# Spare products of TensorE at three waits of an adaLN block, and rounding engines chosen job by job

## The chip, the cores and the metric

The kernel runs as one program on the 8 cores of one Trainium2 chip. Cores 0 to 3 are one die, 4 to 7 the other. The metric is the device time in microseconds of the slowest core. An engine here is TensorE (PE, and PEld for its weight loads), VectorE (DVE), ScalarE (ACT), GpSimd (POOL) or SyncE (SP, which only issues DMAs). Each runs its own list of instructions in order, and they wait for one another through semaphores.

## The reference

```python
mod = silu(c) @ wmod                        # c: 2 x 512, wmod: 512 x 3072, six rows of 512 for each batch
sa, ca, ga, sb, cb, gb = ...                # ga and gb kept at least 0.25 from zero, with their sign
h = layernorm(x) * (1 + ca) + sa            # x: 2 x 2048 x 512
q, k, v = h @ q_w.T + q_b, h @ k_w.T + k_b, h @ v_w.T + v_b        # 16 heads of 32
qp, kp = elu(q) + 1, elu(k) + 1
kv = einsum('bhsd,bhse->bhde', kp, v)       # one 32 x 32 matrix for each head, over all 2048 rows
z  = einsum('bhsd,bhd->bhs', qp, kp.sum(2))
x = x + ga * ((qp @ kv / (z + 1e-6)) @ o_w.T + o_b)
h = layernorm(x) * (1 + cb) + sb
gate, up = h @ lut[gate_idx].T, h @ lut[up_idx].T                  # 1376 outputs, a table of 16 values
x = x + gb * ((silu(gate) * up) @ lut[down_idx].T)
```

## The kernel before

**Who does what.** A batch has 2048 rows and four cores. Each core needs the keys and values of all 2048 rows of its batch, but only 512 rows of its own for queries, output and feed-forward. So it goes through 4 groups (g) of 512 rows, its own last. A group has 4 tiles (t) of 128 rows; T = 4g + t counts the tiles, 0 to 15. Products in two halves (fp16 high and low) are three matmuls of 512 columns (`three`, L972 to L974).

**A group's rows.** VectorE takes the statistics (`stat_rows`, L622), GpSimd turns them into scale and shift (L376 to L379) and writes the normalized rows (L389), TensorE transposes them (`xT`, L1036), ScalarE rounds them to the high half (`h_hi`, L431). The low half is the difference. For groups 1 to 3 TensorE makes it: `rest` (L1043) adds minus the high half to the bank, and ScalarE copies the bank (`h_rest`, L436). For group 0 VectorE subtracts directly (`h_lo`, L629). `TURN_AT` and `REST_AT` say in which tile of the group before each of the four chunks is turned and rested: for groups 2 and 3 the chunks 0 to 3 are rested in tiles (1, early), (1, late), (2, early), (2, late) of the group before; for group 1 in (1, late), (2, early), (2, late), (3, early).

**A tile T.** TensorE: `key(T)`, its bias (L1064), the rest and transposes due, one product for the modulation rows (`small_use`), `value(T)`, `key_values(T - 1)` (L1078), in the last group also `query(t)`. ScalarE: Relu and Exp of the keys (`k_acts`, L443 and L445), copies, decode up to `ACT_TILE[2T]`, `v_copy`, more copies, in the last group `q_acts`, decode up to `ACT_TILE[2T + 1]`. VectorE: `kp_tile` (L794), in the last group `qp_sum`, decode up to `DVE_TILE[2T]`, `small_use`, statistics of the group after the next, decode up to `DVE_TILE[2T + 1]`. `key(T)` waits for kp of tile T - 2, `key_values(T)` for kp and v of tile T.

**The bank `small`.** One bank holds in turn 22 modulation and bias products; each waits until the one before has been read (`free`, `small_read`). Tile 3's is the value bias, which VectorE reads in `value_bias` (L803); tile 4's is the first of `ga` (L985).

**Decode.** The feed-forward weights come as codes of 4 bits. 17 jobs u (11 of gate and up, 6 of down, mostly 2048 numbers for each partition) make them in fp16 high and low halves. ScalarE makes 8 leaves for a job (L492) and then the job's high half (`high_part`, L473); it counts 9 places for each job, place 9u + 4 being the high part of job u - 1. VectorE counts 5 steps for each job: masks of job u + 1 (L664, four), two takes (L670), the low part of job u - 1 (`low_part`, L706), two takes, one take. The decode is not done in one piece: written lists (`DVE_PRE`, `DVE_TILE`, `DVE_CHAIN`, `DVE_FFN`, and the same for ACT) say up to which step or place each engine has to have come at each point of its other work. DVE step 5u + 1 needs leaf 4 of job u, step 5u + 3 all 8.

**Before the tiles** VectorE's order is: decode to `DVE_PRE[0]`, statistics of group 0, decode to [1], `1 + ca`, half of the rows of group 0, decode to [2] and [3] around the bound and scale of W_K, decode to [4], the low halves of W_K (L653) and of group 0, decode to [5], the scale of W_V, decode to [6], W_V, decode to [7], the key bias, statistics of group 1, decode to [8].

**Behind tile 15** (`DVE_CHAIN`, `ACT_CHAIN`): VectorE makes the mean's operand (L908, L911), decodes to `DVE_CHAIN[0]` and then to [1], and waits for z. TensorE transposes the operand (L1136), ScalarE copies it (L557); TensorE makes z (L1143), ScalarE copies it (L560), VectorE takes the reciprocal (L920). Meanwhile TensorE multiplies the mean by `o_w` (L1150). Then come the spread of the reciprocal to the heads (L1157), VectorE's scaling of the queries (L929), the output products (L1163), and the second norm tile by tile: VectorE (L936 to L940), GpSimd (L401 to L404), TensorE's transposes (L1168). ScalarE and VectorE make its two halves (L567, L944, L946), and `gate_up(0)` starts with the first chunk of them.

**Feed-forward.** For j = 0 to 10: gate and up products (24 matmuls), from j = 2 on the down products of j - 2 (12 matmuls). Silu is ScalarE's (L584), the product VectorE's (L954), its halves ScalarE's (L576) and GpSimd's (L409).

## Time and profile before

| | us |
|---|---|
| median of 3 runs (range) | 332.24 (330.76 to 332.71) |
| the profiled execution, whole | 332.42 |
| span of its slowest core (core 6); all cores | 330.6; 328.3 to 330.6 |
| busy in it: PE, DVE, ACT, POOL | 262.4, 268.4, 255.2, 75.2 |
| TensorE's first product with rows of group 1 (L1036) | at 73.08 |
| end of the last `key_values` | at 201.92 |
| first gate product | at 237.99 |
| end of the last down product | at 326.4 |

A row of the page's groups, and of the view of groups, reads: line, engine, operation, what is written from what, shapes, count, then busy us and mean ns of one, then the engine's idle time ahead of them and who ended it. A timeline row has the start, the time from there to the end, the instructions (x their number, if several of a kind were merged), and in brackets the idle time ahead. TensorE's matmuls overlap: the pace is read from their starts. The granted clock is a share of 2.4 GHz; 0.50 is 1.2 GHz.

### The profile page before, as it was taken

What the parts mean: (1) busy time and instruction counts of PE and PEld (TensorE: products, weight loads), DVE (VectorE), ACT (ScalarE), POOL (GpSimd) and SP (SyncE); (2) the same over time, 40 slices, a digit from 0 to 9 for tenths busy, and PEclk for the clock granted to TensorE, in tenths of its full rate; (3) what the DMA queues carried; (4) which work ended last, traced back from release to release, by engine and by line L of the source; (5) the groups of instructions that cost most, each with busy time, mean ns of one, the idle gap of its engine ahead of it and who ended that gap; (6) DMA issues with size and microseconds to landing.
All of it is one profiled execution on the core that took longest, in us unless ns stands there. A gap on an engine that the chain in (4) does not pass through costs nothing.

```text
span 330.6 us, 4382 instructions; the slowest of 8 cores (328.3 to 330.6 us)
## 1 busy us (share of the span) xinstructions
PE 262.4 (79%) x1636; PEld 120.6 (36%) x1636; DVE 268.4 (81%) x363; ACT 255.2 (77%) x300; POOL 75.2 (23%) x86
## 2 busy tenths in 40 slices
PE   0404759319952999999999994989499999999994
PEld 0202513115410454454544442334244444444451
DVE  2399989959999999719989986688599997999725
ACT  5798968569999999989999996700399959896620
POOL 4044000270077000960000000006301212150423
PEclk9999878758985899999999999699879999999999
DMA  5999970004000000082000000000000000000003
GB/s 149 329 252 323 324 229 1 0 2 141 2 0 1 2 0 2 3 241 95 16 2 14 0 19 0 0 2 6 0 0 1 2 0 0 3 0 0 2 0 127
DMA packets 11269, 18.92 MB, mean 57 GB/s; under 512 B 1040, under 2 KB 3184, under 8 KB 11248
## 3 DMA queue, kind: packets, MB, share of 16 engines
q1 hardware_dynamic: 11248, 18.64, 18.5%
q8 instruction: 13, 0.21, 0.3%
q14 instruction: 8, 0.07, 0.1%
HBM read 17.59 MB, written 1.05 MB: 56 GB/s over the span
## 4 chain that ended last, share of the span: by engine, by line
PE 59%; DVE 18%; ACT 9%; DMA 6%; issue 3%; POOL 3%; SPq 1%; DVEq 0%; ACTq 0%; POOLq 0%
PE bank L972 16%; PE bank L973 15%; PE bank L974 15%; DVE leaves L670 7%; DMA index_ring<-in_gu 6%; ACT leaves L492 5%; PE bank L1163 3%; PE bank L985 2%; DVE w_split L653 2%; PE bank L1150 2%; DVE stats L622 1%; PE bank L1078 1%; PE bank L1036 1%; ACT w_split L459 1%; DVE ffn_words L706 1%
## 5 line engine op out<-in xcount | busy, mean ns | idle before, releaser
L492 ACT ACTIVATE leaves<-bit_masks,lut_s,lut_step 128x1024 f32<-128x1024 uint8 (+2 forms) x136 | 153.9, 1194 | 3.8 <-DVE bit_masks L664 3.0
L670 DVE COPY_PREDICATED leaves<-bit_masks,leaves 128x2048 f32<-128x2048 uint8 (+2 forms) x68 | 126.0, 1852 | 5.1 <-ACT leaves L492 3.7
L972 PE MATMUL bank<-w_split,h_all 128*128 128x512 f16 x128 | 50.9, 397 | 5.8 <-ACT h_all L436 3.4
L973 PE MATMUL bank<-w_split,h_all 128*128 128x512 f16 x128 | 50.8, 397 | 0.0
L974 PE MATMUL bank<-w_split,h_all 128*128 128x512 f16 x128 | 50.6, 395 | 0.0
L972 PE MATMUL bank<-h_all,ffn_words 128*128 128x512 f16 (+1 forms) x88 | 34.6, 393 | 1.9 <-DVE h_all L946 1.9
L973 PE MATMUL bank<-h_all,ffn_words 128*128 128x512 f16 (+1 forms) x88 | 34.4, 391 | 0.0
L974 PE MATMUL bank<-h_all,ffn_words 128*128 128x512 f16 (+1 forms) x88 | 34.4, 390 | 0.0
L409 POOL TENSOR_TENSOR w_split<-w_split 128x512 f16<-128x512 f32 (+1 forms) x11 | 18.6, 1698 | 67.3 <-ACT w_split L576 67.3
L376 POOL TENSOR_SCALAR ve<-mv 128x4 f32<-128x4 f32 x4 | 9.1, 2277 | 96.5 <-DVE mv L625 96.5
L473 ACT ACTIVATE ffn_words<-leaves 128x1024 f16<-128x1024 f32 (+2 forms) x17 | 17.3, 1016 | 12.4 <-DVE leaves L670 12.4
L664 DVE TENSOR_SCALAR bit_masks<-index_ring 128x256 uint32<-128x256 uint32 (+2 forms) x51 | 13.8, 326 | 15.6 <-DMA index_ring<-in_gu 15.5
L972 PEld LDWEIGHTS bank<-w_split,h_all 128*128 128x128 f16 x128 | 13.2, 103 | 29.3 <-issue 9.9
L670 DVE COPY_PREDICATED leaves<-index_ring,leaves 128x1024 f32<-128x1024 uint8 (+2 forms) x17 | 22.6, 1330 | 1.4 <-DVE sc L834 0.2
L985 PE MATMUL bank<-ffn_words,silu_b 128*32 128x512 f32 x48 | 9.0, 830 | 16.1 <-DMA ffn_words<-in_wmod 9.0
L1036 PE MATMUL bank<-ident,xh 128*128 128x128 f32 x64 | 11.9, 331 | 11.7 <-POOL xh L389 11.7
L706 DVE TENSOR_TENSOR ffn_words<-leaves,ffn_words 128x1024 f16<-128x1024 f32 (+2 forms) x17 | 19.8, 1166 | 0.7 <-ACT ffn_words L473 0.7
L401 POOL TENSOR_SCALAR ve<-mv 128x1 f32<-128x1 f32 x4 | 1.8, 443 | 79.9 <-DVE mv L940 79.7
L567 ACT ACTIVATE ke<-bank,mod 128x512 f32<-128x512 f32 x4 | 3.0, 776 | 21.7 <-PE bank L1168 20.8
L974 PEld LDWEIGHTS bank<-w_split,h_all 128*128 128x128 f16 x128 | 13.0, 102 | 16.5 <-issue 2.6
L973 PEld LDWEIGHTS bank<-w_split,h_all 128*128 128x128 f16 x128 | 12.9, 101 | 13.9 <-issue 3.0
L794 DVE SCALAR_TENSOR_TENSOR kp<-bank,sc,ke 128x512 f32<-128x512 f32 x16 | 11.9, 746 | 6.2 <-ACT ke L445 6.2
(154 smaller groups left out, 443.0 us busy)
## 6 DMA issues: line engine op xcount, KB each, us to landing
ffn_words<-in_wmod SPq DMA_DIRECT2D x6, 1024.0 KB, 13.4
xg<-in_x SPq DMA_DIRECT2D x4, 1024.0 KB, 14.1
index_ring<-in_gu SPq DMA_DIRECT2D x10, 128.0 KB, 8.6
ffn_words<-in_kwT SPq DMA_DIRECT2D x1, 1024.0 KB, 13.0
ffn_words<-in_vwT SPq DMA_DIRECT2D x1, 1024.0 KB, 17.7
ffn_words<-in_qwT SPq DMA_DIRECT2D x1, 1024.0 KB, 15.0
xg<-in_owT SPq DMA_DIRECT2D x1, 1024.0 KB, 10.5
out<-xg SPq DMA_DIRECT2D x4, 256.0 KB, 2.1
```

The source lines that it names most:

```text
L409: pool.tensor_tensor(hid[i][0:m, 1], hid_f[j % 2][0:m], hid[i][0:m, 0], ALU.subtract).then_inc(hid_done, 1)
L473: act.activation(job_halves(u)[0], value, ACT.Copy).then_inc(high_done, 1)
L492: act.activation(leaf[0:r, leaf_slot(u, k), 0:w * n], mask[0:r, u % 2, 0, 0:w * n], ACT.Identity, scale=lut_step[0:r, k:k + 1], bias=lut_s ...
L664: dve.tensor_scalar(dst, codes, 0x01010101 << i, None, ALU.bitwise_and).then_inc(masked, 1)
L670: dve.copy_predicated(out[:, :, 0:w * n], on.to_broadcast([r, kept, w * n]), data[:, :, 0:w * n]).then_inc(picked, 1)
L706: dve.tensor_tensor(lo, value, hi, ALU.subtract).then_inc(low_done, 1)
L794: dve.scalar_tensor_tensor(kp[:, T % 2], bank[2 + 2 * (T % 2)][:], c1(C_INV_K), ke[:, T % 2], ALU.mult, ALU.max).then_inc(kp_done, 1)
L972: pe.matmul(dst, a_hi, b_hi, start=start, stop=False, skip_group_check=True)
L973: pe.matmul(dst, a_hi, b_lo, start=False, stop=False, skip_group_check=True)
L974: return pe.matmul(dst, a_lo, b_hi, start=False, stop=stop, skip_group_check=True)
L985: last = pe.matmul(small[HEAD * k:HEAD * k + HEAD], vec(k), src[:, k], start=True, stop=True, tile_position=(0, HEAD * k), skip_group_chec ...
L1036: last = pe.matmul(xT_bank(g, c)[:, t * P:(t + 1) * P], xh[:, t, c * P:(c + 1) * P], ident[:], is_transpose=True, start=(t == 0), stop=(t ...
```

## The change

Three stretches of spare products are put on TensorE: 20 ahead of the wait for the mean's operand, 7 ahead of the wait for the last tile's normalized rows, 8 behind the last transposes. Each is a product of the key bias's operands (128 x 512, bf16) into a bank that nobody reads before it is written anew. Two activations of one column make ScalarE load the Exp table at the start, and the Silu table behind tile 15. `HIGH_ON_ACT` leaves 9 of the 17 high parts on ScalarE; those of jobs 4, 6, 7, 8, 9, 13, 14 and 16 become a VectorE copy right behind the job's last take. `REST_ON_PE` leaves 9 of the 12 differences on TensorE and ScalarE; chunk 3 of group 1 and chunks 1 and 2 of group 3 become VectorE's `h_lo`, with a counter `h_dve_done` of its own. All eight lists of the decode are new.

```diff
@@ -70,14 +70,20 @@
 MADE = LEAVES + 1
-DVE_PRE = [2, 5, 5, 6, 8, 10, 13, 13, 14]
-DVE_TILE = [15, 15, 15, 20, 21, 22, 25, 27, 27, 30, 31, 33, 33, 34, 34, 35, 35, 38, 38, 41, 41, 42, 42, 44, 44, 47, 47, 50, 52, 52, 52, 52]
-DVE_CHAIN = [53, 53, 53, 54, 55, 56, 56, 56]
-DVE_FFN = [58, 62, 62, 62, 62, 64, 67, 70, 70, 70, 70, 74, 75, 75, 79, 82, 82, 83, 83, 84, 86, 86]
-ACT_PRE = [8, 8, 18, 18, 24, 26, 27]
-ACT_TILE = [29, 32, 33, 36, 37, 44, 47, 51, 54, 57, 59, 60, 64, 64, 67, 67, 68, 71, 72, 75, 77, 80, 80, 81, 85, 87, 91, 91, 94, 96, 96, 99]
-ACT_CHAIN = [99, 99, 103, 103]
-ACT_FFN = [106, 106, 109, 110, 116, 116, 121, 121, 121, 127, 127, 131, 135, 139, 139, 139, 147, 150, 150, 150, 154, 154]
+WARM_MEAN, WARM_ROWS, WARM_GATE = 20, 7, 8
+HIGH_ON_ACT = [1, 1, 1, 1, 0, 1, 0, 0, 0, 0, 1, 1, 1, 0, 0, 1, 0]
+REST_ON_PE = [1, 1, 1, 0, 1, 1, 1, 1, 1, 0, 0, 1]
+DVE_PRE = [0, 3, 3, 5, 9, 11, 13, 13, 15]
+DVE_TILE = [15, 17, 17, 19, 21, 22, 24, 28, 29, 30, 30, 30, 30, 33, 33, 34, 34, 36, 36, 39, 41, 41, 41, 43, 43, 47, 51, 51, 51, 51, 51, 51]
+DVE_CHAIN = [51, 52, 52, 53, 54, 54, 54, 55]
+DVE_FFN = [59, 59, 62, 63, 64, 64, 64, 67, 68, 71, 71, 75, 75, 75, 81, 82, 82, 82, 82, 83, 85, 86]
+ACT_PRE = [4, 8, 18, 20, 26, 26, 27]
+ACT_TILE = [30, 33, 35, 36, 37, 43, 48, 52, 54, 54, 57, 59, 61, 61, 65, 65, 66, 69, 70, 72, 75, 75, 79, 81, 81, 82, 91, 91, 91, 94, 94, 94]
+ACT_CHAIN = [98, 98, 103, 103]
+ACT_FFN = [105, 110, 111, 111, 119, 119, 120, 120, 122, 122, 126, 126, 136, 140, 140, 144, 144, 148, 148, 151, 154, 154]
 USES = "CA_R CA_C MAXK SA_R SA_C MAXV BK_R BK_W MAXQ BV_R BV_W GA_R GA_W BQ_R BQ_C CB_R CB_C SB_R SB_C MAXH GB_R GB_W".split()
...
@@ -238,6 +244,16 @@
             return sc[:, i:i + 1]
+        def rests(n):
+            return sum(REST_ON_PE[:max(0, n - KC)])
+        def rows_ready(eng, n):
+            if rests(n):
+                eng.wait_ge(h_done, rests(n))
+            eng.wait_ge(h_dve_done, n - rests(n))
         def rows_of(j):
@@ -416,6 +432,7 @@
             act.activation(silu_c[:], ct[:], ACT.Silu).then_inc(silu_done, 1)
+            act.activation(c1(C_WARM), ct[:, 0:1], ACT.Exp)
             def sum_abs(w):
@@ -432,7 +449,7 @@
             def h_rest(g, c):
-                act.wait_ge(rest_done, KC * (g - 1) + c + 1)
+                act.wait_ge(rest_done, rests(KC * g + c + 1))
                 act.activation(h[g % 2][:, 1, c], xT_bank(g, c)[:], ACT.Copy).then_inc(h_done, 1)
@@ -477,7 +494,7 @@
                     if k == HALF or u == len(JOBS):
-                        if u:
+                        if u and HIGH_ON_ACT[u - 1]:
                             high_part(u - 1)
@@ -538,13 +555,15 @@
                     for c in rested(g, t, 0):
-                        h_rest(g + 1, c)
+                        if REST_ON_PE[KC * g + c]:
+                            h_rest(g + 1, c)
                     leaves_to(ACT_TILE[2 * T])
                     v_copy(T)
                     for c in turned(g, t, 1):
                         h_hi(g + 1, c)
                     for c in rested(g, t, 1):
-                        h_rest(g + 1, c)
+                        if REST_ON_PE[KC * g + c]:
+                            h_rest(g + 1, c)
                     if T in (2, 3):
@@ -552,6 +571,7 @@
                     leaves_to(ACT_TILE[2 * T + 1])
+            act.activation(c1(C_WARM), ct[:, 0:1], ACT.Silu)
             leaves_to(ACT_CHAIN[0])
...
@@ -697,11 +717,17 @@
                     take(u, 3, top, leaf[0:r, 5:6], 1)
+                    if not HIGH_ON_ACT[u]:
+                        dve.wait_ge(picked, PICKS * (u + 1))
+                        dve.tensor_copy(job_halves(u)[0], value_of(u)).then_inc(high_done, 1)
+            def value_of(u):
+                r, w, n = job_shape(u)
+                return leaf[0:r, first_leaf(u), 0:w * n].rearrange("p (w n) -> p w n", w=w)
             def low_part(u):
-                r, w, n = job_shape(u)
                 hi, lo = job_halves(u)
-                value = leaf[0:r, first_leaf(u), 0:w * n].rearrange("p (w n) -> p w n", w=w)
+                value = value_of(u)
                 dve.wait_ge(high_done, u + 1)
@@ -883,6 +909,9 @@
                         qp_sum(t - 1)
+                    for c in rested(g, t, 0):
+                        if not REST_ON_PE[KC * g + c]:
+                            h_lo(g + 1, c)
                     look_to(DVE_TILE[2 * T])
@@ -890,6 +919,9 @@
                         stat_rows(g + 2, range(2 * t - 2, 2 * t))
+                    for c in rested(g, t, 1):
+                        if not REST_ON_PE[KC * g + c]:
+                            h_lo(g + 1, c)
                     look_to(DVE_TILE[2 * T + 1])
@@ -973,6 +1005,11 @@
                 return pe.matmul(dst, a_lo, b_hi, start=False, stop=stop, skip_group_check=True)
+            def keep_busy(spare, count):
+                for i in range(count):
+                    pe.matmul(spare[:], kb_ones[:], kb_parts[:], start=True, stop=True, skip_group_check=True)
             def free(use):
@@ -1031,7 +1068,7 @@
                 if g:
-                    pe.wait_ge(h_done, KC * g + max(c - 1, 0))
+                    rows_ready(pe, KC * g + max(c - 1, 0))
                 for t in range(TILES):
...
@@ -1113,7 +1150,8 @@
                     for c in rested(g, t, 0):
-                        rest(g + 1, c)
+                        if REST_ON_PE[KC * g + c]:
+                            rest(g + 1, c)
                     for c in turned(g, t, 0):
...
@@ -1130,6 +1169,7 @@
             key_values(ALL_TILES - 1)
+            keep_busy(bank[3], WARM_MEAN)
             pe.wait_ge(q_read, TILES - 1)
@@ -1163,9 +1203,13 @@
             for t in range(TILES):
+                if t == TILES - 1:
+                    keep_busy(o_bank[0], WARM_ROWS)
                 pe.wait_ge(xn2_done, t + 1)
                 for c in range(KC):
                     pe.transpose(x2T_bank[c][:, t * P:(t + 1) * P], xh[:, t, c * P:(c + 1) * P], ident[:]).then_inc(x2T_done, 1)
+            keep_busy(o_bank[0], WARM_GATE)
             def gate_up(j, w):
```

## Rows read from the trace of the kernel before

**Rows 1.** The page: busy time by engine, and the chain by engine.

```profile
PE 262.4 (79%) x1636; PEld 120.6 (36%) x1636; DVE 268.4 (81%) x363; ACT 255.2 (77%) x300; POOL 75.2 (23%) x86
...
PE 59%; DVE 18%; ACT 9%; DMA 6%; issue 3%; POOL 3%; SPq 1%; DVEq 0%; ACTq 0%; POOLq 0%
```

**Rows 2.** Windows: stretch, its us, busy us (instructions) by engine, granted clock, DMA.

```profile
170.00:201.50 31.50, 31.50 (x270) 13.87 (x270) 27.50 (x41) 28.51 (x35) 0.00 (x0) 1.00 0.03 9
...
280.00:326.00 46.00, 46.00 (x214) 21.45 (x213) 36.65 (x40) 29.59 (x37) 13.28 (x8) 1.00 0.01 5
```

**Rows 3.** Waits: who waited for whom; us in total, times, longest.

```profile
PE bank L985 <- DVEq L615: 7.6, 4, 6.1
```

**Rows 4.** Windows of 1 us around the two falls of the clock.

```profile
206.00:207.00 1.00, 0.06 (x1) 0.09 (x2) 0.96 (x3) 0.93 (x1) 0.00 (x0) 0.54 0.00 0
...
236.00:237.00 1.00, 0.11 (x2) 0.00 (x0) 0.30 (x1) 1.00 (x2) 0.00 (x0) 0.90 0.00 0
```

**Rows 5.** Chain of waits: start, us, what; products of 512 columns at both clocks.

```profile
114.17 0.22 PE bank L974
...
239.00 0.43 PE bank L974
```

**Rows 6.** Timeline of VectorE, tiles 0 to 3: start, us, instruction [idle before].

```profile
72.11 0.75 DVE L794 SCALAR_TENSOR_TENSOR kp<-bank,sc,ke 128x512 f32<-128x512 f32 x1 [2.36 <-ACT ke L445]
74.66 0.29 DVE L634 TENSOR_REDUCE sc<-bank 128x1 f32<-128x128 f32 x1 [1.80 <-PE bank L1013]
...
96.65 0.75 DVE L794 SCALAR_TENSOR_TENSOR kp<-bank,sc,ke 128x512 f32<-128x512 f32 x1 [0.67 <-ACT ke L445]
...
102.69 1.63 DVE L670 COPY_PREDICATED leaves<-index_ring,leaves 128x1024 f32<-128x1024 uint8 x1
104.22 0.67 DVE L803 TENSOR_TENSOR vb_row<-bank,vb_row 128x512 f32<-128x512 f32 x1
```

**Rows 7.** Groups of instructions: busy us, mean ns, idle before.

```profile
L492 ACT ACTIVATE leaves<-bit_masks,lut_s,lut_step 128x1024 f32<-128x1024 uint8 (+2 forms) x136 | 153.9, 1194 | 3.8 <-DVE bit_masks L664 3.0 <-DVE leaves L670 0.8
L670 DVE COPY_PREDICATED leaves<-bit_masks,leaves 128x2048 f32<-128x2048 uint8 (+2 forms) x68 | 126.0, 1852 | 5.1 <-ACT leaves L492 3.7
...
L629 DVE TENSOR_TENSOR h_all<-bank,h_all 128x512 f16<-128x512 f32 x4 | 2.5, 694 | 0.0
...
L944 DVE CAST h_all<-ke 128x512 f16<-128x512 f32 x4 | 1.7, 422 | 3.4 <-ACT ke L567 3.4
...
L445 ACT ACT_TABLE_LOAD x1 | 1.3, 1283 | 0.0
```

**Rows 8.** Timeline of all engines from tile 15 to the spread products.

```profile
198.75 0.75 DVE L794 SCALAR_TENSOR_TENSOR kp<-bank,sc,ke 128x512 f32<-128x512 f32 x1
...
201.46 0.46 PE L1078 MATMUL bank<-v_one,kp 128*32 128x33 f32 x32
...
202.91 0.62 ACT L503 ACTIVATE xh<-xh 128x512 f32<-128x512 f32 x1
...
206.94 1.09 PE L1136 MATMUL bank<-ident,w_split 128*128 128x128 f32 x4 [5.01 <-DVE w_split L911]
...
208.06 0.60 ACT L557 ACTIVATE w_split<-bank 128x512 f32<-128x512 f32 x1 [1.13 <-PE bank L1136]
...
209.82 5.22 PE L1150 MATMUL bank<-xg,w_split 128*128 128x512 f32 x8
...
210.59 3.35 DVE L920 RECIPROCAL w_split<-w_split 128x512 f32<-128x512 f32 x1 [2.66 <-ACT w_split L560]
...
214.97 1.14 PE L1157 MATMUL bank<-w_split,head_in 32*128 32x512 f32 x8
```

**Rows 9.** Timeline, second norm to the first gate products.

```profile
235.46 0.66 PE L1168 MATMUL bank<-ident,xh 128*128 128x128 f32 x4 [1.82 <-POOL xh L404]
...
237.99 0.58 PE L972 MATMUL bank<-h_all,ffn_words 128*128 128x512 f16 x1 [1.88 <-DVE h_all L946]
...
240.35 0.69 DVE L946 TENSOR_TENSOR h_all<-ke,h_all 128x512 f16<-128x512 f32 x1
```

13 lines of the change are left out of this document (7 added, 6 removed).

## The prediction

> **What bounds the kernel now.** I read the page first. TensorE is busy 79% of 330.6 us, VectorE 81%, and the chain that ended last lies 59% on TensorE and 18% on VectorE [rows 1]. So no engine bounds the whole, and the stages were read one by one. The windows show TensorE without a gap and at full clock in the later attention tiles (31.50 of 31.50 us) and in the feed-forward part (46.00 of 46.00) [rows 2]: there only TensorE's own work, or an earlier arrival, moves the end. TensorE's waits tell where arrival is decided. One of 6.1 us, the longest of four in its row, is for a `small_read` that VectorE gives [rows 3]; one of 5.0 us stands ahead of the mean [rows 8]; an earlier one, for the rows of group 1, depends on that group's statistics. After two waits the granted clock is half: it is 0.54 in 206 to 207 us and 0.90 in 236 to 237, on the way down to 0.50 [rows 4]. Matmuls of 512 columns then start 0.43 us apart instead of 0.215 [rows 5]: these are the two levels, 1.2 and 2.4 GHz.
>
> **The change, part by part.** The sum is against the profiled execution, 332.42 us (the median of the runs is 332.24, 0.2 below).
>
> *Tile lists up to tile 4.* The 6.1 us wait ends when `value_bias` (L803) has freed `small`. VectorE reaches it at 104.22, after kp of tile 3 at 96.65 and steps 22, 23 and 24 [rows 6]. The new lists stop at 24 there instead of 25, so step 24 (from 102.69 to 104.22, 1.5 us) comes behind. One `h_lo` is put ahead instead (row 3 of group 1); its kind lasts 0.69 and starts 0.6 after its neighbour [rows 7]. kp of tile 3 is released by ScalarE's exponential [rows 6], and ScalarE has one leaf less ahead of that (end at 43, not 44): 1.2 us by the mean of a leaf [rows 7]. Together 1.5 - 0.6 + 1.2 = **2.1 us** earlier. The moved difference is then there at about 95.5 + 0.7 + 0.7 = 96.9. TensorE's products for group 2's start wait for it, and what is behind them is the same 6.1 us wait, which hides a shift of it either way.
>
> *Before it.* The statistics of group 0 are put ahead of decode steps 0 and 1, which have to be done anyway. Ahead of the split of W_K there are now steps 5 to 8 instead of 6 and 7: two takes of 1.85 us [rows 7] and four masks more, some 4 us. But both lists have the same 13 steps done ahead of group 1's statistics, so I keep 0; the bounds are -0.5 and +4. The Exp table load (1.28 us, [rows 7]) leaves ScalarE's first tile, where the next kp was not yet due; 0. VectorE's idle 2.36 and 1.80 us at tiles 0 and 1 [rows 6] are filled by steps 15 and 16, and kp of tile 2 comes some 4 us earlier. Then the next takes wait for leaves 36 to 39, which ScalarE makes when TensorE has given it its tile. So I let nothing of that through; the bound is the whole 4.2 us, as a gain.
>
> *Rounding elsewhere.* Three `rest` products leave TensorE. Two of them are in group 3, where TensorE has no gap: 2 x 0.215 = **0.4 us**. The third is in the waits above. VectorE gets two more `h_lo` (1.4 us) and eight highs (jobs 4, 6 to 9, 13, 14, 16). The nearest row is the cast of 512 columns, 0.422 us [rows 7], so 0.84 for 1024 columns and 6.7 us for the eight (bounds 3.4, if the width cost nothing, and 9.6, at a leaf's 1.19). I take 6.7, as it is the same operation. ScalarE loses as much and it had idle time. In the later tiles TensorE needs kp of tile T only one tile on. The tightest place is the end: kp of tile 15 starts at 198.75 and `key_values(15)` at 201.46 [rows 8]. With TensorE 2.5 us earlier the need is at 198.96. The last leaves ahead of the exponential (91 to 93, three in one piece, 3.6 us) leave kp's end about where it would have to be, 198.7 by my count of ScalarE's queue from tile 13 on. Cost 0, with 0.2 us to spare: this is the weak place. If the cover goes, each late microsecond is one.
>
> *Mean.* TensorE is free from 201.9 and the transposes start at 206.94, released by VectorE [rows 8]. Twenty spare products with the operands of the key bias: none of this use is in the trace, so by the rows of 512 columns 20 x 0.215 = 4.3 us at full clock and 8.5 at half [rows 5]. The clock is still full when they start, since it falls only in 206 to 207 [rows 4]; I take 4.3, inside the 5.0, cost 0 (bound +3.5). They keep the clock full. Then `o` weights (L1150), 5.22 us with the first half at half clock, would take 8 x 0.43 = 3.4. But what is late next is the reciprocal (3.35 us from 210.59 [rows 8]), and here the lists work against the gain. VectorE now does step 51 (two takes, 3.8 us) between the mean's operand (206.8) and the reciprocal, which so starts at 210.6 as before and ends at 213.95. The Silu load (1.28, as the Exp load) and three leaves end on ScalarE at 203.5 + 1.3 + 3.5 = 208.3; the mean's copy (0.6) and the weights follow, to about 212.5, before the reciprocal's end. The spread products (L1157) start at 214.0 instead of 214.97: **1.0 us**.
>
> *Second norm.* Seven spare products (1.5 us) stand in the wait between the third and fourth transpose (1.82 us idle ahead of 235.46 [rows 9]), eight (1.7 us) in the 1.9 us ahead of the first gate product at 237.99. At full clock both fit, cost 0; at half they last 3.0 and 3.4. The first 13 gate products start 0.43 apart, so the fifteenth, two on at full clock, starts near 237.99 + 12 x 0.43 + 0.43 + 0.3 = 243.8 [rows 5, 9]. At full clock the last quarter of h2 sets them: it starts at 240.35 and is there at 241.04; product 10 starts then and product 15 at 241.09 + 5 x 0.215 = 242.17. That is **1.6 us**. The Silu load before the first silu (1.3 us on ScalarE) goes too; TensorE did not wait there.
>
> Here a rule speaks against it. The rows show the clock falling in 236 to 237, with transposes and waits for rows on TensorE ahead of it [rows 4, 9]. The Trainium skill, page "TensorE: Matmul & The Clock Gate", Part 4, says that transposes don't count as busy for the clock in the same way; that agrees with the fall, and it would leave the spare products alone to hold the clock. By the rule the sum could be C's below, 330.4; by the rows of 202 to 206, where an idle stretch as long as these waits left the clock full, it stays 327.3.
>
> *Sum:* -2.1 - 0.4 - 1.0 - 1.6 = -5.1, 332.4 - 5.1 = **327.3 us**. In the feed-forward part this arrives in full, as TensorE has no gap there; three of the eight highs lie there, 2.5 us, and VectorE is busy 36.65 of 46.00 us in its larger part [rows 2].
>
> **Rivals.**
> *B, tile 4 does not move.* If group 1's statistics come late by 2 us or more (the W_K split), the 2.1 is lost: 329.4. For it: the wider early steps. Against: the same 13 steps.
> *C, the clock falls at the second norm all the same.* The spare products then run at half and the eight last 3.4 us, 1.5 past the first gate product, which the gate pays on top of the lost 1.6: -5.1 + 3.1 = -2.0, 330.4. For it: a short wait with transposes brought the clock down. Against: there are now products in both waits ahead of the fall.
> *D, VectorE becomes the bound (slower).* Its place is tiles 5 to 15. Five of the highs (4.2 us) and three differences (2.1) are 6.3 us more before kp of tile 15. If they all end on TensorE's path, tile 4's gain is lost too: 332.4 + 6.3 - 1.0 - 1.6 = 336.1. It decides once kp of tiles 13 to 15 ends more than 2.7, 1.6 and 0.2 us later than I have it. Against: VectorE is busy 27.50 of 31.50 us there, so 4.0 us is free in that stretch alone [rows 2].
> *E, the filled idle time comes through.* 4.2 us at tiles 0 and 1 less 0.6 that overlaps what I count: -5.1 - 3.6, 323.7. Against: the leaves that VectorE then waits for, as above.
> *F, denser products bring the clock down.* Each tenth of the clock lost in the 46.0 us of [rows 2] would cost 4.6 us or more, so two tenths end above 336. No dense row is below 1.00 [rows 2]. The Trainium skill, same page, Part 1, says that a die falls to 13/16 of the clock once three cores run dense products; the trace does not agree.
> *G, the change doesn't do what it says:* the tables are loaded again where they were and the clock falls twice; 332.
>
> **How the numbers follow.** Chances: the forecast 0.44, B 0.17, C 0.10, D 0.12, E 0.13, F 0.01, G 0.03. About 1% (3.3 us) is what a measurement can tell from no change. Faster by over 1% (below 329.0): 0.8 of the forecast's, E, a third of B and C, together 0.57. Slower (above 335.6): 0.7 of D and F, with something for an early price of the W_K split that stays, 0.12. Within: 0.31. The range leaves out D, F and E's far end: 322.7 to 332.7.
>
> **What would show it.** Right: clock 1.00 from 202 to the end; `value_bias` near 102; L1157 about 1 us behind the reciprocal's start of before plus 3.4; gate products 0.215 apart after h2; no TensorE gap in tiles 5 to 15. Wrong: a wait of TensorE for kp or v in tiles 13 to 15 (D), the wait for group 1's rows ending later (B), a clock of 0.5 behind the second norm (C).

## The result, and the profile after

The changed kernel takes **333.34 us** (median of 11 runs) where the kernel before takes 332.04 beside it: ratio **1.0041**, 95% interval 1.0026 to 1.0056 (here and below, runs in which some cores ran at a lower clock throughout are left out of the ratios). It is 1.3 us slower, and my forecast was 327.3, in a range that ended at 332.7. That counts as no change by my bound of 1%, but the five microseconds that I had counted are not there, and the sign is the other one.

The page of after, its busy time by engine and its chain by engine, answers [rows 1]; the windows answer [rows 2] (stretch, its us, busy us by engine, granted clock, DMA):

```profile
PE 262.0 (79%) x1651; PEld 121.6 (37%) x1668; DVE 278.1 (84%) x374; ACT 247.7 (75%) x291; POOL 86.9 (26%) x86
...
PE 55%; DVE 17%; ACT 13%; POOL 6%; issue 4%; DMA 3%; SPq 1%; DVEq 0%; ACTq 0%; POOLq 0%
```

```profile
170.00:201.50 31.50, 31.20 (x264) 14.19 (x267) 26.66 (x41) 27.47 (x35) 0.00 (x0) 1.00 0.03 9
...
207.00:216.50 9.50, 7.21 (x31) 2.83 (x33) 9.40 (x10) 9.13 (x10) 0.00 (x0) 1.00 0.00 0
...
238.00:244.00 6.00, 5.20 (x24) 1.72 (x22) 5.14 (x13) 5.02 (x7) 0.00 (x0) 1.00 0.00 0
```

On this core the chip did what the change says: the granted clock is 1.00 at both places where it had fallen to half [rows 4], and TensorE is almost without a gap in the late attention tiles. It did so on seven of the eight cores. On core 4 the clock was at half from 216.8 to 220.3 us, in the output products ahead of the second norm, and that core's norm took 22.52 us instead of 21.43. ScalarE lost 7.5 us and VectorE gained 9.7. But **GpSimd is busy 86.9 us instead of 75.2, though its instructions are the same 86**, and its share of the chain doubled, from 3% to 6%. That is the first line to stop at. Of the 11.7 us, 3.5 lie in the normalized rows of group 1 and 1.0 in the second norm, the two places below. The rest lies elsewhere, as in the low halves of the feed-forward products (10 instructions, 20.7 us instead of 17.5), and the table below shows no loss for it.

Which stage gained and which lost is read by cutting the span at seven marks of the timeline and taking the median over the eight cores, since the slowest core is another one in each run. The marks: the first statistics of group 1 (the first of their instructions is at 60.96 on the slowest core before), its first transpose, `value_bias` [rows 6], the end of the KV products, the first spread product [rows 8], the last transposes of the second norm, the first gate product [rows 9], TensorE's last product.

```
us, median of 8 cores            before   after   e1      e4      e16
to the statistics of group 1      60.98   61.25   61.19   61.95   60.66
to its first transpose            12.11   14.86   12.11   12.11   12.11
to value_bias                     31.63   29.48   32.08   29.30   29.26
to the end of the KV products     96.66   96.64   96.84   97.11   97.09
to the first spread product       12.54   12.02   10.84   12.02   12.15
to the last transposes            20.49   21.43   20.46   21.43   21.42
to the first gate product          2.54    2.54    2.54    2.54    2.68
to TensorE's last product         88.16   87.37   86.82   87.38   87.40
measured, ratio to before             1  1.0041  0.9891  0.9945  0.9929
```

(e1, e4 and e16 are runs told of below.) After less before: the gains that I had forecast are there, -2.15 to `value_bias`, -0.5 at the mean, -0.8 behind the gate; and two losses that I had not, **+2.75** ahead of the first transpose of group 1 and **+0.94** in the second norm. The two losses are the subject. (The row to `value_bias` has 31.1 to 31.2 or 32.1 us by core in the kernel before and in experiment 1; what decides between the two stays open, and so the -2.15 is 1.7 to 2.6.)

The timeline of VectorE and GpSimd of after shows the first (start, us, instruction, idle before):

```profile
70.58 0.75 DVE L684 TENSOR_SCALAR bit_masks<-index_ring 128x256 uint32<-128x256 uint32 x3
...
71.88 4.08 DVE L690 COPY_PREDICATED leaves<-bit_masks,leaves 128x2048 f32<-128x2048 uint8 x2
...
70.01 6.57 POOL L405 TENSOR_SCALAR xh<-xg,rstd,nmr 128x512 f32<-128x512 f32 x4 [0.22 <-POOL nmr L395]
```

GpSimd's four row normalizations of group 1 last 6.57 us; the same four last 3.04 in the kernel before (its row is below). Beside them now stand VectorE's masks and selections of table steps 15 and 16, which the new lists put into the first of the two idle times of [rows 6], 2.36 us (of the second, 1.80 us, 1.61 is still there). GpSimd ends at 76.58 and TensorE's first transpose of group 1 starts at 76.64. TensorE's waits show who pays:

```profile
PE bank L1073 <- POOL xh L405: 14.4, 1, 14.4
```

It was 11.7 us before. The second loss has the same form, in the last tile of the second norm:

```profile
234.24 1.30 DVE L690 COPY_PREDICATED leaves<-index_ring,leaves 128x1024 f32<-128x1024 uint8 x1
...
234.40 1.16 POOL L417 TENSOR_SCALAR ve<-mv 128x1 f32<-128x1 f32 x1 [0.79 <-DVE mv L972]
```

A GpSimd instruction that lasts 0.19 us in the second and third tile of the same run ends 0.02 us after the selection that began before it. The kernel before had the same sign in its own trace, in rows that I did not read:

```profile
68.46 1.28 DVE L670 COPY_PREDICATED leaves<-index_ring,leaves 128x1024 f32<-128x1024 uint8 x1
...
68.58 1.19 POOL L379 TENSOR_TENSOR nmr<-nmr,rstd 128x4 f32<-128x4 f32 x1
69.99 3.04 POOL L389 TENSOR_SCALAR xh<-xg,rstd,nmr 128x512 f32<-128x512 f32 x4 [0.22 <-POOL nmr L379]
...
98.45 4.11 DVE L670 COPY_PREDICATED leaves<-bit_masks,leaves 128x2048 f32<-128x2048 uint8 x2
...
97.60 8.09 POOL L389 TENSOR_SCALAR xh<-xg,rstd,nmr 128x512 f32<-128x512 f32 x4 [0.22 <-POOL nmr L379]
```

The instruction at 68.58 ends 0.03 us after the selection beside it; in after, where the selection stands elsewhere, it lasts 0.20. The last row is larger still: group 2's four rows, with selections beside them, last 8.09 us where group 1's last 3.04, so the whole price stood in the trace of before. (TensorE's waits show none for them.) Group 1's scale and shift pay it before and after the change: L376 at 63.79 lasts 2.26 us beside the selections at 63.62, and the same instruction (L392 there) lasts 0.20 at 94.52 in after. That one is on the path, and no run moves it. The Trainium skill, page "SBUF — State Buffer", section "Who interferes with whom", says that a VectorE instruction with two inputs in SBUF contends with a GpSimd instruction that reads SBUF. A selection reads mask and leaves; by that rule the trace agrees, with 1.19 against 0.20 us and 6.57 against 3.04.

### The profile page after: what moved, and what is told of

The parts are those of the page before. It is cut to its first block, busy times and chain, and to the rows that moved or that the text cites. A ratio compares the mean times of both kernels' runs of the same rounds, so it can differ in the third digit from the quotient of the medians.

```text
span 331.4 us, 4450 instructions; the slowest of 8 cores (328.5 to 331.4 us)
## 1 busy us (share of the span) xinstructions
PE 262.0 (79%) x1651; PEld 121.6 (37%) x1668; DVE 278.1 (84%) x374; ACT 247.7 (75%) x291; POOL 86.9 (26%) x86
## 3 DMA queue, kind: packets, MB, share of 16 engines
HBM read 17.59 MB, written 1.05 MB: 56 GB/s over the span
## 4 chain that ended last, share of the span: by engine, by line
PE 55%; DVE 17%; ACT 13%; POOL 6%; issue 4%; DMA 3%; SPq 1%; DVEq 0%; ACTq 0%; POOLq 0%
PE bank L1004 15%; PE bank L1005 14%; PE bank L1006 14%; ACT leaves L509 7%; DVE leaves L690 6%; PE bank L1203 3%; DMA xg<-in_x 3%; PE bank L1022 2%; PE bank L1073 2%; POOL xh L405 2%; ACT w_split L476 2%; PE bank L1115 2%; POOL ve L392 2%; DVE stats L642 1%; POOL rstd L393 1%
## 5 line engine op out<-in xcount | busy, mean ns | idle before, releaser
L690 DVE COPY_PREDICATED leaves<-bit_masks,leaves 128x2048 f32<-128x2048 uint8 (+2 forms) x68 | 128.8, 1895 | 6.4 <-ACT leaves L509 5.0
L425 POOL TENSOR_TENSOR w_split<-w_split 128x512 f16<-128x512 f32 (+1 forms) x11 | 21.8, 1987 | 63.1 <-ACT w_split L596 63.1
L1004 PE MATMUL bank<-h_all,ffn_words 128*128 128x512 f16 (+1 forms) x88 | 33.4, 379 | 0.8 <-DVE h_all L978 0.8
L1006 PE MATMUL bank<-h_all,ffn_words 128*128 128x512 f16 (+1 forms) x88 | 33.4, 379 | 0.0
L1005 PE MATMUL bank<-h_all,ffn_words 128*128 128x512 f16 (+1 forms) x88 | 33.4, 379 | 0.0
L392 POOL TENSOR_SCALAR ve<-mv 128x4 f32<-128x4 f32 x4 | 5.7, 1431 | 94.1 <-DVE mv L645 94.1
L417 POOL TENSOR_SCALAR ve<-mv 128x1 f32<-128x1 f32 x4 | 3.7, 932 | 75.8 <-DVE mv L972 75.7
L405 POOL TENSOR_SCALAR xh<-xg,rstd,nmr 128x512 f32<-128x512 f32 x14 | 21.9, 1578 | 0.9 <-POOL nmr L395 0.9
L732 DVE TENSOR_TENSOR ffn_words<-leaves,ffn_words 128x1024 f16<-128x1024 f32 (+2 forms) x17 | 20.8, 1223 | 0.0
L460 ACT ACTIVATE ke<-bank,sc 128x512 f32<-128x512 f32 x16 | 10.9, 681 | 10.0 <-remote 10.0
L1004 PE MATMUL bank<-ffn_words,w_split 128*128 128x512 f16 (+1 forms) x44 | 16.7, 379 | 0.4 <-POOL w_split L425 0.4
L642 DVE BATCH_NORM_STATS2 stats<-xg 128x6 f32<-128x512 f32 x16 | 10.1, 681 | 8.0 <-DMA xg<-in_x 7.8
```

The source lines that it names most:

```text
L392: link(pool.tensor_scalar(ve[:], mv[:, :, 1], X_SCALE ** -2, LN_EPS * X_SCALE ** -2, ALU.mult, ALU.add))
L405: pool.tensor_scalar(xh[:, t], xg[:, g % 2, t], rstd[:, t:t + 1], nmr[:, t:t + 1], ALU.mult, ALU.add).then_inc(xn_done, 1)
L425: pool.tensor_tensor(hid[i][0:m, 1], hid_f[j % 2][0:m], hid[i][0:m, 0], ALU.subtract).then_inc(hid_done, 1)
L642: dve.bn_stats(stats[:, t], xg[:, g % 2, t]).then_inc(stats_raw, 1)
L690: dve.copy_predicated(out[:, :, 0:w * n], on.to_broadcast([r, kept, w * n]), data[:, :, 0:w * n]).then_inc(picked, 1)
L732: dve.tensor_tensor(lo, value, hi, ALU.subtract).then_inc(low_done, 1)
```

## The experiments

**1. The spare products alone.** The kernel before, its lists and roundings, plus the three groups of spare products.

```diff
+            keep_busy(bank[3], 20)        # ahead of q_read, the mean
+                if t == TILES - 1:
+                    keep_busy(o_bank[0], 7)
+            keep_busy(o_bank[0], 8)       # ahead of the gate
```

> The kernel before with the three stretches of spare products and nothing else of the change. If they keep the clock full and the old lists let the gain through: the weights of the mean start and end earlier, the reciprocal starts about 1.3 us earlier (transposes and z at full clock), the spread products some 2.3 us, the first gate products 1.6 us: 3 to 4 us faster than before, so 328 to 329. If the rival holds (the reciprocal and the second norm set the path, clock or not): under 1.5 us faster. If the spare products stand in the way: slower.

Measured: **0.9891** (0.9873 to 0.9909), 3.6 us faster. By the cut, 1.7 us at the mean and 1.3 behind the gate by the median core, 2.2 and 1.6 on the slowest, because the cores of before differ by when their clock comes back (12.16 to 13.05 us to the spread product) and those of this run don't (10.84 on all). The mean's gain is near the 2.3 us that this run's text expected, and twice the 1.0 us of the prediction, which had VectorE's step 51 in the way:

```profile
209.46 3.70 PE L1156 MATMUL bank<-xg,w_split 128*128 128x512 f32 x8
...
210.23 3.35 DVE L920 RECIPROCAL w_split<-w_split 128x512 f32<-128x512 f32 x1 [1.33 <-ACT w_split L560]
...
213.73 1.14 PE L1163 MATMUL bank<-w_split,head_in 32*128 32x512 f32 x8 [0.57 <-DVE w_split L920]
```

VectorE is idle 1.33 us ahead of the reciprocal, so the reciprocal starts as soon as ScalarE has its input.

**2. The changed kernel without them.**

```diff
-WARM_MEAN, WARM_ROWS, WARM_GATE = 20, 7, 8
+WARM_MEAN, WARM_ROWS, WARM_GATE = 0, 0, 0
```

> The changed kernel with 0 spare products at all three places; lists, table loads and rounding engines stay. If the spare products are worth what the trace of the changed kernel suggests (clock 1.00 in both stretches): 2.5 to 3.5 us slower than the changed kernel, about 336. If they are worth nothing because VectorE sets the path there: the same 333.3. Either way it shows what the lists and rounding engines alone cost against before: plus 3 to 4 if the early tiles carry the loss.

Measured: 1.0047 (1.0032 to 1.0063), against 1.0041 with them. **The same 35 products are worth 1.1% in one kernel and under 0.1%, within the interval, in the other**, though they keep the clock at 1.00 through the waits in both (on all eight cores of experiment 1, on seven of after).

```profile
209.59 3.82 DVE L690 COPY_PREDICATED leaves<-bit_masks,leaves 128x2048 f32<-128x2048 uint8 x2
213.47 3.35 DVE L952 RECIPROCAL w_split<-w_split 128x512 f32<-128x512 f32 x1
...
207.00:216.50 9.50, 6.68 (x20) 2.56 (x20) 9.31 (x12) 8.48 (x10) 0.00 (x0) 0.82 0.00 0
```

The new list puts the two selections of step 51 between the mean's operand and the reciprocal, with no idle time between them. With the clock at 0.82 or at 1.00, the spread product comes 12.16 or 12.02 us after the KV products.

The order of VectorE is not all of it; the cores separate two things. Half clock lasted 3.5 us in this stretch on some cores and 7 us on others. By the time from the KV products to the spread product:

```
us                          order of before           new order
full clock                  10.84 (experiment 1)      12.02 (after)
half clock for 3.5 us       12.16 (cores 1, 2)        12.15 (experiment 2, seven cores)
half clock for 7 us         12.25 to 13.05            13.06 (experiment 2, core 1)
```

So a fall of 3.5 us costs 1.3 us in the old order and 0.1 in the new, and a fall of 7 us still costs 1.0 in the new: seven of the eight cores of experiment 2 had the cheap fall. Behind the gate it is alike. The part to TensorE's last product is 87.35 to 87.40 us on five cores, as in after (87.37), but 88.01 on one and 88.60 on two, where the half clock reached further into the gate products. None of those three was the slowest core of this execution.

**3. The selections beside the rows, alone.** The kernel before, with steps 15 and 16 put into VectorE's idle time between tiles 0 and 1, and step 14 ahead of tile 0, as the changed kernel has them.

```diff
-DVE_PRE = [2, 5, 5, 6, 8, 10, 13, 13, 14]
-DVE_TILE = [15, 15, 15, 20, ...
+DVE_PRE = [2, 5, 5, 6, 8, 10, 13, 13, 15]
+DVE_TILE = [15, 17, 17, 20, ...
```

> The kernel before with VectorE's decode step 14 ahead of tile 0 and steps 15 and 16 (masks and two takes) between kp of tiles 0 and 1, as the changed kernel has them; nothing else. Theory port: VectorE's takes stand beside GpSimd's four row normalizations of group 1 (3.04 us in all before, 6.57 in the changed kernel), so they last about 6.5 us again and TensorE's transposes of group 1 start 3 to 3.5 us later; the end 2 to 3 us later. Rival early lists (only the later W_K split and later statistics cost): row normalization 3.0 us as before, same time or up to 2 us faster, as idle VectorE time is used. Rival rounding engines: no change either.

Measured: 1.0085 (1.0065 to 1.0104), 2.8 us slower.

```profile
72.15 4.07 DVE L670 COPY_PREDICATED leaves<-bit_masks,leaves 128x2048 f32<-128x2048 uint8 x2
...
70.28 6.54 POOL L389 TENSOR_SCALAR xh<-xg,rstd,nmr 128x512 f32<-128x512 f32 x4 [0.22 <-POOL nmr L379]
```

**4. The selections behind the rows, in the changed kernel.**

```diff
-DVE_PRE = [..., 13, 13, 15]
-DVE_TILE = [15, 17, 17, 19, ...
+DVE_PRE = [..., 13, 13, 14]
+DVE_TILE = [15, 15, 15, 19, ...
```

> The changed kernel with steps 14 to 18 placed as in the kernel before (14 behind kp of tile 0, 15 to 18 in the second half of tile 1), all else as changed. Theory port: the normalization lasts about 3 us, the transposes of group 1 start near 74 instead of 76.6, the end 2 to 3 us earlier than the changed kernel: about 331. Rivals early lists and rounding engines: as the changed kernel or slower, 333 to 336, since VectorE does the same work later.

Measured: **0.9945** (0.9928 to 0.9961), 1.0% faster than the changed kernel. The rows are back to their old length, and VectorE to its idle time:

```profile
74.79 0.75 DVE L820 SCALAR_TENSOR_TENSOR kp<-bank,sc,ke 128x512 f32<-128x512 f32 x1 [3.49 <-ACT ke L462]
...
71.54 3.04 POOL L405 TENSOR_SCALAR xh<-xg,rstd,nmr 128x512 f32<-128x512 f32 x4 [0.22 <-POOL nmr L395]
```

Done both ways (experiments 3 and 4), with 14.86 and 12.11 us to the first transpose on the median core, this is the cause of the larger loss: filling 3.5 us of VectorE's idle time cost 3 us of GpSimd's, on the path.

**5. Step 51 behind the reciprocal as well.** Experiment 4, with

```diff
-DVE_CHAIN = [51, 52, 52, 53, 54, 54, 54, 55]
+DVE_CHAIN = [51, 51, 51, 53, 54, 54, 54, 54]
```

> The changed kernel with the early steps as in e4_takes_behind_rows and also DVE_CHAIN = [51, 51, 51, 53, 54, 54, 54, 54]: step 51 (two takes) no longer stands ahead of the reciprocal but behind it, and step 54 (the take beside GpSimd's last normalization) goes into the feed-forward part. Theory (steps put in VectorE's gaps cost where somebody waits for VectorE or GpSimd): reciprocal about 1.2 us earlier behind the last key_values than in the changed kernel (8.55), the last tile's normalization 1.0 us shorter, so some 2 us faster than e4: about 329. Rival (the mean's weights or ScalarE's leaves and table load set the spread product): 331 as e4.

Measured: 1.0064 (1.0039 to 1.0088). The spread product does come 1.0 us sooner (11.02), but the part to the last transposes takes 24.64 us instead of 21.43, and the feed-forward part 89.28 instead of 87.38. The edit has two parts, as it also moves the last selection of the chain (54 instead of 55); the 1.9 us of the feed-forward part are that one's, as experiment 13 shows alone. The norm with that selection moved takes 20.46 us in experiment 13, so 4.2 us are to be accounted for there, and they are two things (two windows, then the timeline):

```profile
234.00:235.00 1.00, 0.93 (x5) 0.64 (x6) 0.00 (x0) 0.00 (x0) 0.75 (x3) 0.75 0.00 0
235.00:236.00 1.00, 1.00 (x4) 0.41 (x3) 0.00 (x0) 0.00 (x0) 0.88 (x2) 0.50 0.00 0
...
234.61 3.19 PE L1011 MATMUL bank<-kb_parts,kb_ones 128*128 128x512 bf16 x7
235.39 0.77 POOL L420 TENSOR_SCALAR xh<-xg,rstd,nmr 128x512 f32<-128x512 f32 x1
237.59 0.76 PE L1210 MATMUL bank<-ident,xh 128*128 128x128 f32 x4
```

GpSimd has the last tile ready at 236.16, 23.2 us after the spread product (20.4 in experiment 13): 2.8 us for the selections that now stand in front of the norm. But the transposes start at 237.59, because the clock has fallen ahead of the seven spare products, which take 3.19 us at half clock: another 1.4 us, paid to the spare products themselves. The clock falls there on all eight cores of this run. The selections have to be somewhere; this place costs 2.8 us and empties one that was worth 1.0.

**6 and 12. Spare products and the early table loads.** The kernel before with the spare products and

```diff
+            act.activation(c1(C_WARM), ct[:, 0:1], ACT.Exp)
+            act.activation(c1(C_WARM), ct[:, 0:1], ACT.Silu)
```

> The lists, high parts and differences of the kernel before, with the spare products and the two table loads of the change. If the table loads are free: as e1_spare_alone, 3.5 us faster than before. If the Exp load in tile 0 was on the path: up to 1.3 us faster still. If the Silu load ahead of the leaves delays the copies of the mean and of z (1.5 us on ScalarE, 0.4 to 0.9 us of it beyond the wait): up to 0.9 us slower than e1.

> The kernel before with all three groups of spare products and both early table loads, lists and roundings as before. The spare products alone gave 0.9891. If the table loads are hidden (Exp beside the wait for the first indices, Silu in ScalarE's free time at the end of attention), the ratio is the same, 0.988 to 0.990. If the Silu load takes the place of the one that now stands in the FFN's first activation and TensorE waits there, 1.28 us may come off too: 0.985. If the load for Silu runs ahead of an Exp that is still to come, it costs 1.3 to 2.6 us: 0.993 to 0.997.

Run 6 gives no ratio; run 12 is the same kernel again. Measured: 0.9897 (0.9879 to 0.9914) against 0.9891 without the loads. The spread product comes 0.18 us later with them (11.02 against 10.84); in the whole the two table loads cost and bring nothing that the ratio shows.

**7, 10, 11. The roundings under the lists of before.** All moved roundings (7), the three differences alone (10), the eight high parts alone (11); no spare product.

```diff
+HIGH_ON_ACT = [1, 1, 1, 1, 0, 1, 0, 0, 0, 0, 1, 1, 1, 0, 0, 1, 0]   # 7 and 11; 10: all 1
+REST_ON_PE = [1, 1, 1, 0, 1, 1, 1, 1, 1, 0, 0, 1]                    # 7 and 10; 11: all 1
```

> The kernel before with the high parts of eight jobs and three differences moved to VectorE, nothing else (old lists, no spare products, no early table loads). Theory of my prediction: 0.4 us faster to nothing, since VectorE has slack in the later tiles. Rival rounding: VectorE's 7 to 8 us more work comes ahead of kp and of the product of the feed-forward part, 1 to 3 us slower than before.

> The kernel before with three of the twelve differences of the rows (3, 9 and 10 in the order of the jobs) formed by VectorE from the bank instead of by TensorE's product and ScalarE's copy; lists, high parts and all else as before. Theory 1 (VectorE's difference has to wait behind what VectorE is at, here the index DMA that holds it up near 150 us): the two late differences 9 and 10 alone hold TensorE up by the 4.6 and 2.5 us of the run with all roundings moved, and the ratio is 1.008 to 1.012. Theory 2 (the seven high parts on VectorE are what costs: about 1.1 us of VectorE in front of each chain step): this run is within 0.3% of the kernel before, and the run with the high parts alone carries the 1.1%.

> The kernel before with the high parts of the eight jobs marked 0 in the changed kernel cast by VectorE instead of ScalarE; lists, differences and all else as before. Theory 1 (the differences cost): within 0.3% of the kernel before. Theory 2 (the high parts cost): value_bias about 1 us later through the cast ahead of it, ratio 1.003 to 1.011, TensorE's wait in front of the dense products of the middle tiles not above 1 us. My forecast had put all of them at 0 to 0.84 us.

Measured: 1.0109 (1.0073 to 1.0144), 1.0038 (1.0021 to 1.0054) and 1.0071 (1.0051 to 1.0090): both cost, and the parts add up to the whole. TensorE's waits in 7:

```profile
PE bank L1002 <- DVE h_all L647: 7.0, 2, 4.6
PE bank L1071 <- DVE h_all L647: 2.5, 1, 2.5
```

One of the two long ones is a difference on VectorE that is late behind a wait of VectorE for the indices of the next job (idle ahead of the first row, in the last column):

```profile
150.38 0.70 DVE L682 TENSOR_SCALAR bit_masks<-index_ring 128x256 uint32<-128x256 uint32 x3 [8.45 <-DMA index_ring<-in_gu]
...
157.02 0.69 DVE L647 TENSOR_TENSOR h_all<-bank,h_all 128x512 f16<-128x512 f32 x1
```

And in 11 a high part stands right ahead of `value_bias` (L827 there), which comes 33.23 us after the rows instead of 31.63:

```profile
105.80 1.12 DVE L720 CAST ffn_words<-leaves 128x1024 f16<-128x1024 f32 x1
106.84 0.67 DVE L827 TENSOR_TENSOR vb_row<-bank,vb_row 128x512 f32<-128x512 f32 x1
```

Theory 1 and theory 2 of runs 10 and 11 are both half right; neither part alone carries the 1.1%.

**8. The early lists alone.** The kernel before with the changed kernel's lists up to group 1's statistics.

```diff
+DVE_PRE = [0, 3, 3, 5, 9, 11, 13, 13, 14]
+ACT_PRE = [4, 8, 18, 20, 26, 26, 27]
```

> The kernel before with the decode lists of the change ahead of the tiles (DVE_PRE but its last entry as before, and ACT_PRE): statistics of group 0 ahead of the first decode, W_K split later. Theory (both orders do the same 13 steps ahead of group 1's statistics): within 0.5 us of before. Rival early lists: the statistics of group 1 are 0.5 to 1 us later, and the end as much later, up to 1 us slower than before.

No ratio: the one time that can be set beside those of before is 333.12 us, among 332.46 to 333.81. What the early lists can move is when the statistics of group 1 start. On the median core that is at 61.85 us here. Over all traces it is 60.98 to 61.55 in the nine kernels with the old early lists and 60.67 to 62.00 in the nine with the new ones, means 61.3 and 61.5. This speaks for my price of 0, with 0.3 us or so open; it is not a measurement of the whole.

**9. Spare products at the norm and the gate alone.**

```diff
-            keep_busy(bank[3], 20)
```

> The kernel before with the 7 spare products ahead of the second norm's last tile and the 8 ahead of the gate alone, none at the mean. If the two places add up, the gate's first 14 products run in about 4.2 us instead of 5.8 (forecast: -1.6 us, the clock 1.00 from 238 to 244), the mean's chain stays as it was (spread 13.05 us after the end of the KV products) and the kernel is 1.6 us faster: ratio 0.995, and the mean's 20 products are then worth the rest of the 3.6 us that all three places gave together, 2.0 us. If the clock falls again at the second norm when nothing was done at the mean before it (the theory that one gift needs the other), the gate takes 5 us or more and the ratio is 0.998 to 1.000.

Measured: 0.9955 (0.9939 to 0.9971). So norm and gate are worth 0.45% (1.5 us, forecast 1.6) and don't need the mean's products. That leaves 0.64% (2.1 us) for the mean by difference; its products alone were not run. The windows show the one stretch low and the other full:

```profile
207.00:216.50 9.50, 8.48 (x28) 3.02 (x28) 6.48 (x6) 6.41 (x7) 0.00 (x0) 0.72 0.00 0
238.00:244.00 6.00, 5.28 (x23) 1.95 (x24) 5.86 (x8) 5.67 (x6) 0.00 (x0) 1.00 0.00 0
```

**13. The last selection behind the second norm's casts.** The changed kernel with

```diff
-DVE_CHAIN = [51, 52, 52, 53, 54, 54, 54, 55]
+DVE_CHAIN = [51, 52, 52, 53, 54, 54, 54, 54]
```

> The changed kernel with one number of VectorE's list for the attention chain put from 55 to 54: the last table step there (one selection of 1.30 us) then runs behind the casts of the second norm and not beside GpSimd's normalization of its last tile. If VectorE's selection is what stretches GpSimd's first instruction there from 0.19 to 1.16 us, that instruction is back at 0.19 us, the last transposes come 0.95 us sooner after the spread (20.5 us), and the kernel is up to 0.9 us faster than the changed kernel, ratio to the kernel before 1.001 to 1.003 where the changed kernel had 1.0041. If the selection is missed at once in the feed-forward, part of it is given back there and the ratio stays at 1.004.

Measured: 1.0050 (1.0031 to 1.0069), as the changed kernel.

```profile
234.08 0.19 POOL L417 TENSOR_SCALAR ve<-mv 128x1 f32<-128x1 f32 x1 [0.82 <-DVE mv L972]
```

GpSimd is back at 0.19 us and the norm at 20.46, 0.97 us shorter: the cause of the second loss is shown. But the feed-forward part takes 89.28 us instead of 87.37. Its waits of TensorE:

```profile
PE bank L1004 <- POOL w_split L425: 1.4, 1, 1.4
PE bank L1004 <- DVE w_split L986: 0.7, 1, 0.7
```

where the changed kernel has only 0.4 for L425. Here the place beside GpSimd was the cheaper one.

**14 and 15. The roundings taken back under the new lists.** The changed kernel with every high part on ScalarE and every difference by TensorE and ScalarE again (14); that with the edits of experiments 4 and 13 (15).

```diff
-HIGH_ON_ACT = [1, 1, 1, 1, 0, 1, 0, 0, 0, 0, 1, 1, 1, 0, 0, 1, 0]
-REST_ON_PE = [1, 1, 1, 0, 1, 1, 1, 1, 1, 0, 0, 1]
+HIGH_ON_ACT = [1] * 17
+REST_ON_PE = [1] * 12
```

> The changed kernel, its lists and spare products kept, with all high parts on ScalarE and all differences by TensorE and ScalarE again. Theory 1 (the moves cost VectorE's time under any lists: they cost 1.09% with the lists of before, 0.38% for the differences and 0.71% for the high parts): ratio to the kernel before 0.993 to 0.996. Theory 2 (the new lists were fitted to the moved roundings, so that taking them back only loads ScalarE, whose busy time goes from 247.7 to about 255 us): ratio 1.004 to 1.010.

> The changed kernel with the three faults taken out at once: the selections behind GpSimd's rows of group 1 (worth 0.96% alone), the last selection of the chain behind the second norm's casts (0 to 0.3%), the roundings back where they were (theory 1 above: -0.8 to -1.1%; theory 2: 0 to +0.6%). Theory 1: 0.982 to 0.989, better than the kernel before with the spare products alone (0.989). Theory 2: 0.993 to 0.998. If the three don't add up, because one limit hides behind another (the wait for the selections ahead of the reciprocal stays in all of them), near 0.990.

Measured: 1.0095 (1.0071 to 1.0120) and 1.0033 (1.0020 to 1.0047). My first theory, that moved roundings cost under any lists, fell: **under the new lists it is the old place that costs**, 0.5% in 14 against the changed kernel. The stretch to the end of the KV products is 98.49 and 98.85 us instead of 96.64. Of ScalarE's row in 15:

```profile
108.54 1.06 ACT L490 ACTIVATE ffn_words<-leaves 128x1024 f16<-128x1024 f32 x1 [2.05 <-DVE leaves L690]
```

The high part on ScalarE has to wait for VectorE's last selection of the job, 2.05 us here, and what ScalarE owes TensorE stands behind it: TensorE waits 1.8 us for a copy of the rows.

**16. Experiment 4 without spare products.**

```diff
-WARM_MEAN, WARM_ROWS, WARM_GATE = 20, 7, 8
+WARM_MEAN, WARM_ROWS, WARM_GATE = 0, 0, 0
```

> The changed kernel with the selections behind GpSimd's rows of group 1 (0.9945 so far) and none of the spare products. Theory 1: under these lists two selections of VectorE (3.85 us) stand ahead of the mean's reciprocal and casts of the second norm pace the gate, so the spare products bring 0.1 to 0.2% here as in the changed kernel (0.06%): ratio 0.994 to 0.997, and this is what lists and roundings are worth by themselves. Theory 2: with the front 3 us sooner the clock falls at another point of the chain and the spare products matter as much as in the kernel before (1.09%): ratio 1.002 to 1.006.

Measured: **0.9929** (0.9911 to 0.9948), against 0.9945 with them: no difference. The clock falls here too (0.83 in 205 to 206, then 0.50), on all eight cores for 3.5 us, and is back before it has done harm:

```profile
205.00:206.00 1.00, 0.32 (x2) 0.35 (x3) 1.00 (x2) 1.00 (x2) 0.00 (x0) 0.83 0.00 0
208.00:209.00 1.00, 1.00 (x5) 0.44 (x2) 1.00 (x1) 0.30 (x1) 0.00 (x0) 0.50 0.00 0
209.00:210.00 1.00, 1.00 (x3) 0.44 (x3) 0.94 (x2) 1.00 (x2) 0.00 (x0) 0.96 0.00 0
```

```profile
205.45 3.82 DVE L690 COPY_PREDICATED leaves<-bit_masks,leaves 128x2048 f32<-128x2048 uint8 x2
...
208.70 0.60 ACT L580 ACTIVATE w_split<-bank 128x512 f32<-128x512 f32 x1 [1.03 <-PE bank L1183]
...
209.33 3.35 DVE L952 RECIPROCAL w_split<-w_split 128x512 f32<-128x512 f32 x1
```

VectorE's selections end at 209.27 and ScalarE's copy, slowed by the half clock, at 209.30: the two meet. Behind the gate the first six or seven products are 0.43 us apart where the slowest core of before has thirteen [rows 5, 9]; so the part to TensorE's last product is 87.40 against 87.38 with the spare products.

**What it sums to.** Lists and roundings without the selections beside the rows: -0.71% (16). The selections beside the rows: +0.96% (changed kernel against 4). Spare products: 0 (4 against 16, 2 against the changed kernel). That is +0.25% where +0.41% was measured, inside the intervals of the parts. Nothing here beats experiment 1, the kernel before with 35 spare products and nothing else, at 0.989; with the table loads it is the same.

## Why the prediction was wrong, by its steps

- **"Before it", the step that failed.** I saw that steps 15 and 16 fill 4.2 us of VectorE's idle time at tiles 0 and 1 [rows 6], let nothing of it through, and gave the bound as a gain alone. It was a loss of 2.75 us by the cut, 3.2 by the ratio. I asked what VectorE would wait for next, and not who runs beside it: the list of what is behind and beside the moved step left out GpSimd's queue. The rows at 68.46 and 68.58 of the kernel before held the sign, and the 8.09 us of group 2's rows the price. The rest of this step held as far as the runs go: the early steps (experiment 8) and the Exp load (12) show no cost.
- **Tile lists up to tile 4, -2.1.** Right: from the rows' first transpose to `value_bias` 29.48 us instead of 31.63, -2.15 on the median core (the spread of the two kernels leaves 1.7 to 2.6). On the slowest core it was -0.8. It stood behind the 2.75, so `value_bias` came at 106.95 and not at 102.
- **Rounding elsewhere, -0.4 and 0.** Mis-sized in both directions, by what it stands in. The 0.4 us does not appear: from `value_bias` to the end of the KV products it is 96.64 us against 96.66. Under the lists of before it costs 1.09% (3.6 us), where I had 0 as the price and differences and high parts both pay; under the new lists the old place costs 0.5 to 0.8%. A cast of 1024 columns is 0.69 us at its shortest (0.85 by the mean in after), inside my bounds of 0.42 and 1.2. Rival D, VectorE as the bound in tiles 5 to 15, is what experiment 7 shows and what the new lists avoid: TensorE 31.20 of 31.50 us in 170 to 201.5.
- **Mean, -1.0.** The number came out on the slowest core (12.04 instead of 13.05), for a reason that I had half: the reciprocal is bound by VectorE's step 51, as I wrote, and so the spare products give nothing. Without them it is 12.16. I had put the gain of 1.0 down to them and did not see that with VectorE as the later releaser a short fall of the clock hardly counts. In the old order they give 1.7 to 2.2 (experiment 1).
- **Second norm and gate, -1.6.** At the fifteenth gate product it is exact (4.19 us instead of 5.79), and at TensorE's last it is 1.05 on the slowest core, 0.79 by the median; without spare products it is the same on five cores and 0.6 to 1.2 us worse on three (experiment 2). Experiment 1 has 86.82 us in this part, so 0.55 us of the gain is lost further on in the changed kernel. It is one wait of TensorE, ahead of the first down products (265.06 us, 0.78 behind the product before where the pace is 0.22): GpSimd's low half of the feed-forward product ends at 264.91, because ScalarE's high half stood behind five leaves (256.83 to 262.49). Experiment 14 has the same wait, so the roundings don't cause it. The step left out the selection beside GpSimd's last tile, **+0.94**.
- **The rivals.** B's place was right (group 1's rows late, the wait longer) but its mechanism, the W_K split, was not, and it reckoned only 2.1 lost. C did not come in the changed kernel: with products in both waits the clock is at 1.00 there on all eight cores (core 4's fall lies before the norm). In experiment 5 half of it did: the clock fell at the second norm with the same products in place, the seven ran at half and cost 1.4 us, and the gate was spared. So the argument against C, that there are now products in both waits, is not safe. E asked whether the filled idle time comes through, on the gaining side only. The Trainium skill's rule that transposes don't count as busy ("TensorE: Matmul & The Clock Gate", Part 4) is not contradicted by the changed kernel's trace; only the outcome that I had built on it, 330.4, was not seen. F did not come: the windows of dense products, 170 to 201.5 and 280 to 326, are at 1.00 on all eight cores.
- **The sum.** -2.15 (tiles) + 2.75 (rows) - 0.5 (mean) + 0.94 (norm) - 0.8 (gate and behind) + 0.27 (front) = +0.5 us by the median core, against +1.3 measured on the slowest.

## What to carry to other kernels

An idle gap of VectorE is not free while GpSimd works on a path: before filling it, look in the trace for a GpSimd instruction of the same kind whose length differs, and for the VectorE instruction that ends with it. A gain at one wait is worth what the second-latest releaser leaves of it, so a change that also moves the second-latest is to be costed with it, not beside it. Spare products that stand in front of something needed are a small bet: where the clock stays up they fill a wait, and where it has fallen they take twice their time on the path (experiment 5). And where work is moved between engines together with an order written for it, neither half has a price of its own: each was 0.5 to 1.1% worse without the other.
